# Attention in a two-layer network: first scores of query blocks 4 to 7 placed directly ahead of the value products

**Trace summary.** One profiled execution on the slowest core, in us unless ns is written; L12 is line 12 of the kernel. 1 busy time (PEld: TensorE's weight loads), 2 busy tenths in 40 slices (PEclk: granted clock), 3 DMA queues, 4 the chain that ended last, 5 costly groups with the idle time before them and its releaser, 6 DMA issues. The chain is left out here.

```text
span 1739.9 us, 26896 instructions
## 1 busy us (share of the span) xinstructions
PE 1486.6 (85%) x8683; PEld 992.4 (57%) x8683; DVE 1224.1 (70%) x2820; ACT 797.0 (46%) x1384; POOL 1175.2 (68%) x1037
## 2 busy tenths in 40 slices
PE   4799899999999999999999998989976646544994
PEld 3355556665555755655755656888853313313994
DVE  6976766666777576776576623666469998995774
ACT  2146445345444346444344443534466766532441
POOL 3277677667777677777577775454668565877774
PEclk7699999999999999999999999998988868675997
DMA  6253443333332311322222103023466554533336
GB/s 176 61 110 72 81 91 74 86 67 93 74 86 46 77 37 38 74 60 52 50 46 61 41 13 90 9 63 101 112 169 162 126 141 126 136 112 115 91 94 175
DMA packets 129233, 151.72 MB, mean 87 GB/s; under 512 B 15827, under 2 KB 88927, under 8 KB 128712
## 3 DMA queue, kind: packets, MB, share of 16 engines
q1 hardware_dynamic: 121928, 135.40, 32.9%
q0 software_dynamic: 7168, 14.62, 2.8%
HBM read 65.56 MB, written 34.21 MB: 57 GB/s over the span
## 5 line engine op out<-in xcount | busy, mean ns | idle before, releaser
L860 DVE CUSTOM_DVE_ANT_0 ring<-ring,mask 128x128 f32<-128x128 f32 (+7 forms) x512 | 384.7, 769 | 196.9 <-PE ring L714 131.1
L947 ACT ACTIVATE prob<-ring 128x512 f32<-128x512 f32 x576 | 317.4, 598 | 300.3 <-PE ring L731 299.0
L999 POOL TENSOR_TENSOR acc<-acc,prob 128x512 f32<-128x512 f32 x272 | 347.9, 1279 | 87.6 <-ACT prob L947 65.0
L747 PE MATMUL ps_o<-prob,v 128*64 128x256 f32 x2304 | 281.8, 386 | 1.1 <-issue 0.7
L730 PE MATMUL ring<-x,k 128*128 128x512 f32 x576 | 264.0, 458 | 5.4 <-ACT prob L947 5.4
L731 PE MATMUL ring<-x,k 128*128 128x512 f32 x576 | 227.0, 394 | 0.0
L996 POOL TENSOR_TENSOR acc<-prob 128x512 f32<-128x512 f32 x144 | 183.7, 1276 | 41.3 <-ACT prob L947 40.0
L747 PEld LDWEIGHTS ps_o<-prob,v 128*64 128x64 f32 x2304 | 154.3, 137 | 98.2 <-issue 30.9
L3039 POOL TENSOR_TENSOR hc<-st,m_crep 128x1024 f32<-128x1024 f32 x64 | 149.8, 2342 | 75.4 <-DVE st L2725 66.0
L968 POOL TENSOR_TENSOR other<-other,sin 128x512 f32<-128x512 f32 x96 | 122.5, 1276 | 88.5 <-DVE ring L833 88.4
L730 PEld LDWEIGHTS ring<-x,k 128*128 128x128 f32 x576 | 107.9, 187 | 90.2 <-issue 57.0
(11 more groups left out here) (425 smaller groups left out, 3057.6 us busy)
## 6 DMA issues: line engine op xcount, KB each, us to landing
x<-other SPq DMA_DIRECT2D x256, 128.0 KB, 2.3
x_rep<-u_mem SPq DMA_DIRECT2D x64, 512.0 KB, 4.7
x<-rot SPq DMA_DIRECT2D x128, 128.0 KB, 2.3
sorted_in<-zeros SPq DMA_DIRECT2D x3, 1548.0 KB, 11.7
e_sorted<-sorted_in SPq DMA_DIRECT2D x18, 258.0 KB, 3.5
sorted_out<-e_hid SPq DMA_DIRECT2D x18, 256.0 KB, 2.3
slots_in<-zeros SPq DMA_DIRECT2D x2, 2192.0 KB, 15.1
c_rows<-slots_in SPq DMA_DIRECT2D x16, 274.0 KB, 3.2
```

What stands on the lines that cost most here:

```text
L747: mm = e.matmul(ps_o[s * D:(s + 1) * D, qb % 2 * 2 * P:(qb % 2 + 1) * 2 * P], v[g % 2][:, kb, :], prob[i % NPROB][:, s * 2 * P:(s + 1) * 2 ...
L860: e.tensor_tensor_reduce(ps, ps, mask, 1.0, -3.0 * NEG, ALU.add, ALU.min, neg_m[g % 2][:, c, h, qb % QPC:qb % QPC + 1]).then_inc(s1_max.se ...
L947: e.activation(prob[i % NPROB][:, :], banks(("s2",) + key, BANK), ACT.Exp, scale=-1.0).then_inc(s2_exp.sem, 1)
L999: e.tensor_tensor(total[:, :], total[:, :], tile[:, :], ALU.add).then_inc(summed.sem, 1)
```

**Old kernel.**

- median of 3 runs: 1740.18 us (1739.44 to 1740.85)
- the profiled execution: its own time, its span: 1741.59 us, 1739.9 us
- busy over the span: PE, DVE, ACT, POOL: 85%, 70%, 46%, 68%
- stretch 500 to 650 us (attention): PE busy: 145.69 of 150 us
- same stretch: DVE, ACT, POOL busy: 103.18, 62.72, 106.79 us
- same stretch: granted TensorE clock: 1.00

**Computes.**

```
x = L0_attn_hidden_states                       # (4, 1024, 128)
h = _layernorm(x) * (1 + ca) + sa
q = (h @ Wq), 16 heads of 64;  k, v = h @ Wk, h @ Wv, 4 heads of 64
q, k = _apply_rope(q, cos, sin), _apply_rope(k, cos, sin)
scores = jnp.einsum('bkgqd,bkpd->bkgqp', qg, k) * scale
scores = jnp.where(causal, scores, -1e30)
probs = jax.nn.softmax(scores, axis=-1)
out = jnp.einsum('bkgqp,bkpd->bkgqd', probs, v)
x = x + ga * (out @ Wo)
...   # then experts, a selective scan, and experts with capacity
```

**Modification.** The plan moves first scores of query blocks 4 to 7 (`step[3] >= QPC`) later in the list, to just ahead of the next position at which value products stand, if that is less than 0.12 (`NEAR`) away and has not yet been given two pairs (`PER_TURN`). As the plan is one list for all engines, the reductions on VectorE move with them, and the banks of the ring are given out anew. Nothing is computed otherwise.

```diff
+PER_TURN, NEAR = 2, 0.12
...
+    turns = sorted({at for at, step in order if step[0] == "pv"})
+    kept = {}
+    for i, (at, step) in sorted(enumerate(order), key=lambda item: item[1][0]):
+        if step[0] == "s1" and step[3] >= QPC:
+            place = next((t for t in turns if t >= at and kept.get(t, 0) < PER_TURN), None)
+            if place is not None and place - at < NEAR:
+                kept[place] = kept.get(place, 0) + 1
+                order[i] = (place - 0.0001 * (PER_TURN + 1 - kept[place]), step)
```

**Estimate beforehand.** TensorE was taken to bound the attention. Per head group, +3.8 us at 0.6275, 0.8 us given back and about 0.4 us of bank waits made +3.4 us, times 15 +51 us: 1790 us, range 1752 to 1822.

**Outcome.** The kernel now needs 11.3% more time.

The changed kernel takes 1937.1 us (median of 6 runs, 1932.85 to 1939.85) against 1740.14 us before (6 runs): ratio 1.1127, 95% interval 1.1115 to 1.114. The direction was forecast, the size was not: +197 us instead of +51 us.

What follows compares the result with a forecast made beforehand.

Steps and rivals of the forecast that it cites:

- TensorE bounds the attention: Attention: TensorE is busy for 145.69 of 150 us in the stretch shown in the table.
- waits for PSUM banks would outweigh the saved changes of matmul shape: Attention: net +3.4 us per head group, +51 us in all, against 21 us saved by joined pairs; slower 0.86.
- The wait of the third pair: Value products at 0.6275: third pair waits for VectorE's reduction of the first, ending 6.92 us behind the first rotation's product.
- the 57 us (3.8 us times 15): Value products at 0.6275: they begin later because the third pair waits for banks, +3.8 us per head group.
- the sum: Per head group: +3.8 us at 0.6275, 0.8 us back from three other joined pairs, about 0.4 us bank waits: +3.4 us.
- about 0.4 us in bank waits: Three pairs at 0.4682 and two beside the rotations at 1.003: about 0.4 us per head group, an estimate.
- The saving per lone pair: Attention: a lone pair costs 0.55 us, one behind another 0.27 us; joining saves about 0.28 us, five per head group.

**Why the prediction had the direction right and the size wrong.**

**That TensorE bounds the attention, and that waits for PSUM banks would outweigh the saved changes of matmul shape, held.** The changed kernel takes 1937.1 us against 1740.1 us, ratio 1.1127 (1.1115 to 1.114). A wait of up to 4.1 us for VectorE, put into each head group of the kernel before with nothing moved, made it 1825.1 us: none of the idle time was absorbed.

**The main cause is idle TensorE in front of PSUM banks that are not read yet, and slower matmuls behind the idle stretches.** The attention works through 16 head groups, and the results of its first scores (whose row maximum VectorE reduces), second scores and rotations of k and q share a ring of six PSUM banks. Over 14 head groups the attention grew by 199.2 us: 140.9 us of idle TensorE, and 58.3 us that the same 5085 matmuls took longer, with the granted clock at 0.93 instead of 1.00. Of the idle time, waits for VectorE's reductions of first scores rose from 3.9 to 93.1 us.

**The wait of the third pair was read rightly.** In each head group three pairs now stand ahead of the value products at position 0.6275. A pair is a first score made of two matmuls on 64 rows each, and it takes two of the six banks. The prediction said that the third pair takes the banks of the first, whose reduction VectorE ends 6.92 us behind the first rotation's product. It was 6.88 us, and the pair waited 4.45 us. The reduction of another pair, which stood between the two rotations before, had gone from there, but VectorE then waited longer for GpSimd (1.37 us instead of 0.34 us), so the time stayed. In 14 head groups the pairs waited 67.9 us at this place, against 1.9 us before. With the two pairs moved to it left at their old positions, the kernel took 1837.9 us, 99 us less, against the 57 us (3.8 us times 15) that were put down for this place. Of that, 66.4 us in 14 head groups is idle time, 4.7 us each, near the forecast, and 31.6 us is longer matmuls, which were not in it: behind one wait the 24 value matmuls took 4.13 us instead of 2.81 us. The banks are dealt anew in that run as well, and how much of the 99 us that makes was not separated. With the first of the three pairs placed ahead of the rotation's second part on VectorE, the wait of the third fell from 4.45 to 0.76 us in nine of 14 head groups, all waits of the three pairs fell to 22.7 us, and the kernel took 1864.0 us. So the order in which VectorE comes to the reductions makes most of this wait, and not the mere number of pairs.

**The first step that failed: the clock was left out of the sum.** The prediction charged the idle time alone. The kernel before with one wait of 4.1 us more per head group separates the two: 55.7 us of idle time and 26.6 us of longer matmuls in 14 head groups, with the granted clock at 0.96. So each microsecond idle in such stretches cost 0.48 us more behind it. Applied to the changed kernel's 140.9 us that is an estimate of 67 us; measured were 58.3 us. The clock shows in the same 24 value matmuls: 2.81 us at a granted clock of 1.00, which is 2.4 GHz, and 4.45 us in the run with the one wait, after TensorE had been idle for 4.12 us, where the first 2 us had a granted clock of 0.50, which is 1.2 GHz, and the next 2 us 0.65. In the clock records of the changed kernel's trace 150.2 us of the 1084 us are at half clock, and TensorE was busy in 129.2 us of them, so the clock can have cost up to half of that, 64.6 us. The Trainium skill, "TensorE: Matmul & The Clock Gate", Terms, puts the penalty of throttled time at that time times (1 - K/N), so half of it at half clock. By that rule the 150.2 us give an estimate of 75 us; the trace shows 58.3 us. The rule bounds it from above here, since TensorE was idle for 21 us of the time at half clock. Not all added busy time is the clock's: with new bank numbers alone the busy time rose by 7.4 us, of which 6.8 us at half clock can explain at most 3.4 us. Where the rest comes from stays open.

**The second step that failed, and the larger one: "about 0.4 us in bank waits" for all other places.** Without the two pairs at 0.6275 the kernel was still 97 us slower than before, with 107.8 us of idle TensorE in 14 head groups against 33.3 us: +5.3 us per head group, where 0.4 us had been put down. The estimate looked only at the two other positions where pairs and rotations visibly crowd, 0.4682 and 1.003, and was too low even there: in the changed kernel the last pair at 1.003 waited 19.8 us in 14 head groups, 1.4 us each, and next to nothing before. The rest is spread. The pairs outside 0.6275 waited 55 us together in the changed kernel, against 17 us before; steps that the change does not move waited 51 us, against 14 us: first scores of query blocks 0 to 3, second scores and rotations.

The prediction took no account of how the banks are dealt. One greedy rule goes over the whole plan, and pairs need two neighbouring banks, so moving one step can change which bank nearly every later step gets. In the plan with a single pair moved per head group, 1049 of 1262 steps have another bank number, and 318 follow another step in their bank. That this alone costs time was shown directly. With no step moved, and only the bank numbers taken from that plan, the kernel took 1778.2 us (ratio 1.0216, 1.0199 to 1.0234); 11.7 us of its added 30.1 us of idle time in 14 head groups is a wait of that pair itself, whose numbers were meant for a later place. With the pair moved and the old bank numbers kept, it took 1740.8 us (1.0005, 0.9996 to 1.0014). With the pair moved and the new numbers it took 1762.7 us (1.0128, 1.011 to 1.0146). One such new neighbourhood is a rotation's product dealt the bank of the second scores directly ahead, where TensorE waits 0.69 us for ScalarE. This was shown for the single move. How the 5.3 us per head group of the full change divide between new bank numbers and the later places themselves was not separated.

**The saving per lone pair, 0.28 us for each that joins another, was nearly right, and small beside the rest.** With one pair per head group joined to another and the old banks kept, TensorE's busy time fell by 4.95 us in 14 head groups, 0.35 us each; a wait of 0.52 us for that pair's banks took it back. That a change costs something fits the Trainium skill, "TensorEngine Tiling (Array Packing)", Key Properties, by which a change of the tiling mode drains TensorE; the size, a few tenths of a microsecond per pair, is from these runs. The same page, Gotcha 1, says that row tiling raises the pressure on PSUM, since different row tiles write to different banks. Here that is the greater matter: each pair holds two of six banks until VectorE has reduced both, and 0.28 us saved per pair was bought with waits of up to 4.7 us.

**What to carry to other kernels.**

Here, joining a lone pair of matmuls of one shape to another saved about 0.3 us, but it also made their PSUM results fall due together. Before moving them, count the banks they want against the ring, and follow the consumer's queue to the point where it comes to the first of them. Where banks or buffers are dealt out by a rule over the whole schedule, a move of one step is also a new deal for all steps behind it, so compare with the old deal kept, or the two effects are confounded. Where TensorE is nearly always busy, as here, charge a repeated stall of about 4 us with about half as much again for the matmuls behind it (26.6 us for 55.7 us).

**What the runs showed of the hardware.**

Idle stretches of about 4 us, once per head group of 63 us, took the granted clock of the attention from 1.00 to 0.96, and the same 24 matmuls took 4.45 instead of 2.81 us behind one. With the new bank numbers alone, where no wait is longer than 2.5 us, the idle time rose from 33.3 to 63.4 us and the clock stayed at 1.00. The added busy time was 0.48 us per added microsecond idle in the first case and 0.25 us in the second. So idle time cost more in these long stretches than in short ones.
